# Similarity attention as one stepped stage, and expert distances by a small matrix, in a four-layer attention and expert kernel

### What is the reference?

```python
def _L0_xattn_ref(encoder_hc, decoder_hq, w_sim, b_sim, W_qv, b_qv):
    w1, w2, w3 = (w_sim[:d], w_sim[d:2 * d], w_sim[2 * d:])
    Sim = (encoder_hc @ w1)[:, :, None] + (decoder_hq @ w2)[:, None, :] + jnp.einsum('bid,bjd->bij', encoder_hc * w3, decoder_hq) + b_sim[0]
    A = jax.nn.softmax(Sim, axis=2)
    hq_hat = jnp.einsum('bij,bjd->bid', A, decoder_hq)
    Batt = jax.nn.softmax(jnp.max(Sim, axis=2), axis=1)
    hc_bar = jnp.einsum('bi,bid->bd', Batt, encoder_hc)[:, None, :]
    hc_hat = jnp.broadcast_to(hc_bar, encoder_hc.shape)
    feats = jnp.concatenate([encoder_hc, hq_hat, encoder_hc * hq_hat, encoder_hc * hc_hat], axis=-1)
    return feats @ W_qv + b_qv

def _L0_ffn_ref(hidden_states, Wp, bp, We, be, Vg):      # E = 8, TOP_K = 2
    xe = jnp.einsum('ti,eir->ter', x, Vg)
    proj = jnp.einsum('ter,eir->tei', xe, Vg)
    residuals = jnp.linalg.norm(x[:, None, :] - proj, axis=-1)
    rw = jax.nn.softmax(-residuals, axis=1)
    mask = rw > 1.0 / E          # or the largest alone, if no entry of any row is over 1/E; and only the two largest
    fw = rw * mask
    w = fw / fw.sum(axis=1, keepdims=True)
    pretrained_out = hidden_states @ Wp.T + bp
    return pretrained_out + einsum('te,teo->to', w, einsum('ti,eoi->teo', x, We) + be)

x = x + _L0_xattn_ref(_layernorm(x), ctx_1024, ...)
x = x + _L0_ffn_ref(_layernorm(x), ...)
```

### What was edited?

Loading, both norms and the similarity attention become one stage. It runs in 11 steps. In step i TensorE turns the normalised rows of sequence i+1, forms the scores of i, turns the softmax of i-1, attends for i-2 and projects i-3 through six of the eight blocks of W_qv. Every context has buffers of its own, so all loads are issued at the start, in order of use. The term `encoder_hc @ w1` becomes one more column of the score matmuls in place of a product on GpSimd. The softmax over rows is done for two groups of four sequences, and the last two blocks of W_qv are applied for a group when its part is known. The second norm follows each sequence's last addition.

In the gated stage the squared distance of x to its projection y = Vg^T x is computed as x.x + y.(Vg^T Vg - 2I)y. The 64x64 matrices Vg^T Vg - 2I of an expert pair form the diagonal blocks of V2. A second matmul with a two-column mask sums the products of an expert. Routing is done for two groups of four sequences, each with one power on GpSimd, and the first sequence's expert matmuls stand ahead of the flag. All weights are transposed at once, and the biases come from one 65-row matrix. The expert loop adds the base after the experts.

In the excerpt, lines of the gated stage that are only removed are left out.

```diff
-def layer_norm(core):
...
-            dve.wait_ge(self.rstd_ready.sem, b - 1)
+            dve.wait_ge(self.n_ready.sem, b - 1)
...
-def setup(core, io):
...
+    GB = NB // 2
+    STEPS = NB + 3
...
+        ctT = [st.sb(f"ctT{b}", [P, KD, KVP]) for b in range(NB)]
+        ctk = [st.sb(f"ctk{b}", [KT, NKT, D]) for b in range(NB)]
...
+                x(0, 0, 1)
+                core.load(sp, "sim", io)
+                x(1, 1, 2)
+                context(0)
+                x(2, 2, 4)
+                context(1)
+                x(3, 4, NB)
+                sp.dma_start(core.rows[:, :, :], io["rows"].partition_broadcast(P)).then_inc(rows_loaded.sem, 16)
+                context(2)
+                core.load(sp, "W_qv", io)
+                for b in range(3, NB):
+                    context(b)
+                core.load(sp, "gated", io)
...
+                norm.power(pool, 0)
+                norm.power(pool, 1)
...
+                for b in range(NB):
+                    if b + 2 < NB:
+                        norm.power(pool, b + 2)
+                    if b == 0:
+                        pool.wait_ge(rows_loaded.sem, 16)
+                    pool.wait_ge(norm.n_ready.sem, b + 1)
+                    pool.tensor_tensor(X[:, b, :], X[:, b, :], core.rows[0:S, B_QV, :], ALU.add).then_inc(bias_added.sem, 1)
+                for b in range(NB):
+                    norm_out.power(pool, b)
+                    norm_out.finish(pool, b)
...
+                def scores(b):
+                    bank = ps[b % 2]
+                    pe.wait_ge(ew_ready.sem, KD * (b + 1))
+                    pe.wait_ge(ctx_loaded[b].sem, 16)
+                    if b >= 2:
+                        pe.wait_ge(exp_ready.sem, b - 1)
+                        pe.wait_ge(m_ready.sem, b - 1)
+                    for k in range(KD):
+                        pe.matmul(bank[0:S, 0:KV], EW[b % 2][:, k, :], ctT[b][:, k, 0:KV], start=k == 0, stop=k == KD - 1)
+                    for k in range(KD):
+                        ins = pe.matmul(bank[0:S, KV:KV + 1], NT[:, k, token(b)], w["w_sim"][:, W1 + k:W1 + k + 1],
+                                        start=k == 0, stop=k == KD - 1)
+                    ins.then_inc(s_psum.sem, 1)
...
+                def project(b):
+                    unit_out(pe, ("a", b))
+                    pe.wait_ge(nhq_ready.sem, b + 1)
+                    unit_free(pe, ("o", b))
+                    for k in range(KD):
+                        pe.matmul(unit(("o", b))[0:S, 0:D], NT[:, k, token(b)], w["W_qv"][:, k, :], start=k == 0, stop=False)
+                    for k in range(KD):
+                        pe.matmul(unit(("o", b))[0:S, 0:D], HQ[b % 2][:, k, :], w["W_qv"][:, KD + k, :], start=False, stop=False)
+                    for k in range(KD):
+                        ins = pe.matmul(unit(("o", b))[0:S, 0:D], NHQ[b % 2][:, k, :], w["W_qv"][:, 2 * KD + k, :],
+                                        start=False, stop=k == KD - 1)
+                    ins.then_inc(unit_psum.sem, 1)
...
+                rows_turned(0)
+                pe.wait_ge(core.loaded["sim"], core.loads["sim"])
+                for i in range(STEPS):
+                    if i + 1 < NB:
+                        rows_turned(i + 1)
+                    if i in (NB, NB + 1):
+                        out_turned(i - NB)
+                    if i == NB + 2:
+                        out_turned(2)
+                        out_turned(3)
+                    if i < NB:
+                        scores(i)
+                    if 1 <= i <= NB:
+                        turn(i - 1)
+                    if 2 <= i <= NB + 1:
+                        attend(i - 2)
+                    if i == NB + 1:
+                        encoder(1)
+                    if i == NB + 2:
+                        decoded(4)
+                        decoded(5)
+                    if i == 3:
+                        pe.wait_ge(core.loaded["W_qv"], core.loads["W_qv"])
+                    if i >= 3:
+                        project(i - 3)
+                    if i in (3, 7):
+                        maxima(i // 4)
+                    if i in (4, 8):
+                        share(i // 4 - 1)
+                    if i == 5:
+                        encoder(0)
+                    if i in (6, 7):
+                        decoded(i - 6)
+                    if i == 8:
+                        decoded(2)
+                        decoded(3)
+                decoded(6)
+                decoded(7)
+                for b in range(4, NB):
+                    out_turned(b)
...
+                for i in range(STEPS):
+                    if i >= 4:
+                        projected(i - 4)
+                    if i in (4, 8):
+                        top(i // 4 - 1)
+                    if i in (7, 8):
+                        decoded(i - 7)
+                    if i == 5:
+                        taken(0)
+                    if i == 6:
+                        encoded(0)
+                    if i == 9:
+                        taken(1)
+                        decoded(2)
+                        decoded(3)
+                    if i < NB:
+                        maximum(i)
+                    if i + 1 < NB:
+                        weighted(i + 1)
+                    if i < NB:
+                        normalise(i)
+                    if i in (4, 8):
+                        shares(i // 4 - 1)
+                    if 2 <= i <= NB + 1:
+                        product(i - 2)
+                    if i == NB + 1:
+                        encoded(1)
+                    if i == NB + 2:
+                        decoded(4)
+                        decoded(5)
+                    if i + 2 < NB:
+                        norm.finish(dve, i + 2)
+                    if i + 3 < NB:
+                        begin(i + 3)
...
+                pool.memset(V2[:, :, :], 0.0).then_inc(v2_zeroed.sem, 1)
...
+                for g in range(2):
+                    group = slice(g * GB, (g + 1) * GB)
+                    pool.wait_ge(d2_ready.sem, g + 1)
+                    pool.tensor_tensor(R[:, group, :], R[:, group, :],
+                                       core.half[:, 0:GB * E].rearrange("s (b e) -> s b e", e=E),
+                                       ALU.pow).then_inc(root_ready.sem, 1)
...
+                for q in range(4):
+                    for k in range(KD):
+                        ins = pe.matmul(ps[2][:, q * P:(q + 1) * P], w["Vg"][:, k, q * P:(q + 1) * P],
+                                        w["Vg"][:, k, q * P:(q + 1) * P], start=k == 0, stop=k == KD - 1)
+                ins.then_inc(g_psum.sem, 1)
...
+                        ins = pe.matmul(ps[2 + b % 2][:, q * S:(q + 1) * S], V2[:, q, :], yT[b % 2][:, q, :], start=True,
+                                        stop=True)
+                    ins.then_inc(v_psum.sem, 1)
...
+                def lengths(b):
+                    pe.wait_ge(yv_ready.sem, b + 1)
+                    for q in range(4):
+                        at = (b % GB) * E + 2 * q
+                        ins = pe.matmul(ps[4 + b // GB][0:S, at:at + 2], YV[b % 2][:, q, :], core.halves[:, :], start=True,
+                                        stop=True)
+                    ins.then_inc(r_psum.sem, 1)
...
+                project(0)
+                project(1)
+                middle(0)
+                for b in range(NB):
+                    if b + 2 < NB:
+                        project(b + 2)
+                    if b + 1 < NB:
+                        middle(b + 1)
+                    lengths(b)
+                for q in range(4):
+                    experts(0, q)
+                pe.wait_ge(any_ready.sem, 2)
+                for g in range(2):
+                    ins = pe.matmul(ps[6][0:S, 0:1], core.ones[0:S, 0:S], any_over[:, g:g + 1], start=g == 0, stop=g == 1)
+                ins.then_inc(flag_psum.sem, 1)
+                pe.wait_ge(w_ready.sem, 1)
+                pe.transpose(ps[7][0:NB * E, 0:S], W[:, :, :].rearrange("s b e -> s (b e)"),
+                             core.ident[0:S, 0:S]).then_inc(wt_psum.sem, 1)
+                pe.wait_ge(wt_one.sem, 1)
+                pe.wait_ge(wt_ready.sem, 1)
+                base(0)
+                for b in range(1, NB):
                     for q in range(4):
+                        experts(b, q)
+                    base(b)
+                    turn(b - 1)
+                turn(NB - 1)
...
+                    dve.scalar_tensor_tensor(V2[at, :, at], core.ident[at, at].unsqueeze(1).broadcast_to([64, 4, 64]), -2.0,
+                                             ps[2][at, :].rearrange("p (q c) -> p q c", q=4)[:, :, at], ALU.mult,
+                                             ALU.add).then_inc(v2_ready.sem, 1)
...
+                def product(b):
+                    dve.wait_ge(v_psum.sem, b + 1)
+                    if b >= 2:
+                        dve.wait_ge(r_psum.sem, b - 1)
```

(164 more changed lines are left out.)

609 lines of the change are left out of this document (259 added, 350 removed).

### What does the profiler show before the change?

One profiled execution on the slowest core, in us unless ns is written; L12 is line 12 of the kernel. 1 busy time (PEld: TensorE's weight loads), 2 busy tenths in 40 slices (PEclk: granted clock), 3 DMA queues, 4 the chain that ended last, 5 costly groups with the idle time before them and its releaser, 6 DMA issues. The chain is left out here.

```text
span 1390.2 us, 22719 instructions
## 1 busy us (share of the span) xinstructions
PE 1163.6 (84%) x8294; PEld 824.1 (59%) x8294; DVE 643.0 (46%) x1873; ACT 504.3 (36%) x1470; POOL 236.5 (17%) x283
## 2 busy tenths in 40 slices
PE   3797799899999999973567699984999966985998
PEld 2675434445555555542344467754999954664998
DVE  3314545144554455555778568854222233333222
ACT  1313600234434443341345388960222213541221
POOL 3012212300000000003211212211222214320221
PEclk9888989999999999985699979985999985996999
DMA  4605000000000000000010133306988820009992
GB/s 140 207 25 200 23 0 1 21 11 12 12 12 1 12 12 1 1 1 22 3 31 22 52 85 75 79 19 243 356 327 316 275 66 1 3 20 343 333 334 81
DMA packets 30551, 131.20 MB, mean 94 GB/s; under 512 B 5422, under 2 KB 10486, under 8 KB 24582
## 3 DMA queue, kind: packets, MB, share of 16 engines
q1 hardware_dynamic: 26634, 118.74, 24.4%
q0 software_dynamic: 3808, 11.01, 2.9%
HBM read 122.69 MB, written 7.05 MB: 93 GB/s over the span
## 5 line engine op out<-in xcount | busy, mean ns | idle before, releaser
L2093 PEld LDWEIGHTS psum<-XT,gu 128*128 128x128 f32 x1540 | 182.7, 197 | 3.6 <-issue 1.9
L2093 PE MATMUL psum<-XT,gu 128*128 128x128 f32 x1540 | 183.2, 280 | 1.1 <-ACT XT L2281 1.1
L1039 ACT ACTIVATE A<-psum,neg_max 100x361 f32<-100x361 f32 x128 | 72.1, 563 | 192.3 <-DVE neg_max L958 192.3
L2248 DVE TENSOR_TENSOR H<-G,psum 128x256 f32<-128x256 f32 x70 | 29.5, 421 | 186.4 <-ACT G L2293 186.4
L2128 PE MATMUL psum<-wd,H 128*128 128x256 f32 x420 | 96.5, 379 | 0.0
L2293 ACT ACTIVATE G<-psum 128x256 f32<-128x256 f32 x70 | 26.8, 383 | 178.3 <-PE psum L2093 178.3
L951 DVE COPY V<-psum 121x512 f32<-121x512 f32 x48 | 33.2, 692 | 125.9 <-PE psum L864 125.9
L864 PE MATMUL psum<-Wv,ctT 128*121 128x512 f32 x192 | 90.3, 597 | 0.0
L856 PE MATMUL psum<-ctT,Wk 128*128 128x361 f32 x256 | 88.6, 473 | 0.0
L885 PEld LDWEIGHTS psum<-ident,A 100*121 100x121 f32 x384 | 56.3, 192 | 48.5 <-DVE A L967 28.1
L249 POOL TENSOR_TENSOR norm_rstd<-norm_mv,minus_half 100x1 f32<-100x1 f32 x48 | 27.7, 578 | 330.4 <-DVE norm_mv L242 330.4
(11 more groups left out here) (340 smaller groups left out, 2120.4 us busy)
## 6 DMA issues: line engine op xcount, KB each, us to landing
gu<-in_gu SPq DMA_DIRECT2D x35, 1408.0 KB, 8.4
wd<-in_down SPq DMA_DIRECT2D x35, 768.0 KB, 7.2
ctT<-in_ctT SPq DMA_DIRECT2D x32, 363.0 KB, 4.4
V<-in_ctv SPq DMA_DIRECT2D x8, 726.0 KB
ctk<-in_ctk SPq DMA_DIRECT2D x8, 363.0 KB
We<-in_We SPq DMA_DIRECT2D x1, 2048.0 KB
w<-in_w SPq DMA_DIRECT2D x2, 1024.0 KB, 12.5
rows_dram<-N SPq DMA_DIRECT2D x2, 800.0 KB
```

Source lines behind the costliest of these rows:

```text
L1039: act.activation(A[n % 4][:, 0:KV], ps[n % 4][0:S, 0:KV], ACT.Exp, bias=neg_max[:, n % 4:n % 4 + 1], accum_out=total[:, n % 4:n % 4 + 1]). ...
L2093: ins = pe.matmul(out, weights[:, k, :], XT[t % 2][:, k, :], start=k == 0, stop=k == KD - 1)
```

### What were the times without the change?

| | before |
|---|---|
| median of 3 runs | 1387.52 us |
| lowest, highest | 1385.43, 1394.42 us |
| profiled execution | 1391.91 us |
| span of its profile | 1390.2 us |
| mean granted TensorE clock | 0.904 |
| PE busy | 1163.6 us (84%) |
| DVE busy | 643.0 us (46%) |
| ACT busy | 504.3 us (36%) |
| POOL busy | 236.5 us (17%) |

### Did it help?

New time over old: 0.9643, so faster.

| | before | after |
|---|---|---|
| median | 1390.1 us (1385.43 to 1394.42) | 1339.49 us (1337.78 to 1339.89) |
| ratio, 95% interval | | 0.9643 (0.9613 to 0.9674) |
| profiled execution / span of its profile | 1391.91 / 1390.2 us | 1337.78 / 1336.0 us |
| loading, norms and similarity attention end | 119.9 us | 89.8 us |
| the gated stage lasts | 136.4 us | 117.6 us |

The change took off 50.6 us by the medians. The forecast took off 26.5 us (1387.5 to 1361), and 42.5 us at the low end of its range. The spans differ by 54.2 us: 30.1 in the similarity half, 18.8 in the gated half, 5.3 in code that did not change.

What follows compares the result with a forecast made beforehand. The prediction priced the similarity half by TensorE's work plus stalls, and the gated half by distances, routing and experts: 1387.5 - 18 - 10 = 1359.5 us, with 2 us allowed for a lower clock 1361 us, range 1345 to 1377.

Steps and rivals of the forecast that it cites:

- Both terms of the sum: Savings over the kernel before: 18 us in the similarity half and about 10 us in the gated half.
- an allowance of 2 us for a lower clock: Whole kernel: 2 us added because the granted clock may fall when the early gaps are filled.
- TensorE's work: Similarity half: TensorE has about 79 us of work, including about 4 us for added one-column score matmuls.
- Start and stalls: Similarity half: TensorE works from about 11 us, stalls some 6 us while steps fill and some 6 us at the end.
- The gated half: Gated stage: cheaper distances save 9 us, routing and experts net about 1 us; together about 10 us.
- Distances: Gated stage: 46.2 us become about 37 us, as smaller passes and a small matrix replace 64 wide passes.
- Routing gap: Gated stage: 20 us from last product to weights, not shrinking; GpSimd power over 32 columns estimated at 5 us.
- Experts behind the gap: Gated stage: 7 us of first-context experts fill the routing gap and come out of the 76.3 us that follow.
- The strongest way to the other side: First stage: steps cost 12 us instead of 8, clock falls to 0.71; 1391 us. Slower by over 1%: chance 0.03.

Runs made afterwards that it cites:

- run 346: Not a follow-up run: the words say that TensorE ran 346 passes in the first stage of the kernel before, busy for 77.0 us.

### Why was the prediction wrong?

The kernel gained 50.6 us (1390.1 to 1339.5 us) where 26 to 29 us were forecast (1361 us, range 1345 to 1377). The direction was right, and so was where the gain arises: work in the first stage's waits, and a cheaper distance. Both terms of the sum were too small, and the third, an allowance of 2 us for a lower clock, had the wrong sign.

**Main cause.** In the first stage TensorE lost most of its idle time and ran far less at the lower level of its clock. Between its first work at 6.4 us and the end of the stage it ran 380 passes in 69.6 us with 13.7 us idle; before it had run 346 passes in 77.0 us with 33.8 us idle, counted from 9 us on. The stage ends at 89.8 us in place of 119.9, which is 30 of the 50 us: 20 less idle, 7 less busy, and a start 2.6 us earlier than the 9 us. Known passes show the rate. Before, twelve attention passes took 2.72 us or 1.48 us by turns, and the one-column passes behind the softmax over rows ran at a granted clock of 0.50. After the change sixteen of these took 1.84 us:

```profile
42.61 2.72 PE L491 MATMUL psum<-AT,ctk 121*128 121x100 f32 x12
...
46.77 1.48 PE L491 MATMUL psum<-AT,ctk 121*128 121x100 f32 x12
...
52.78 2.72 PE L491 MATMUL psum<-AT,ctk 121*128 121x100 f32 x12
...
70.37 6.99 PE L504 MATMUL psum<-beta,N 100*128 100x1 f32 x32 [0.26 <-DVE beta L409]
```

The idle time went first of all with the early start, the norms inside the stage, the two softmax groups and the own buffers: with these kept and only the W_qv products put back behind the attention of all sequences, it was 15.9 us. But that run was busy for 82.8 us. Two parts of the change were taken away singly:

- The order of the products. With the W_qv products put back, the stage ended at 105.1 us, and the same 381 passes were busy for 82.8 us in place of 69.6. 13.2 of the 15.4 us lost are slower passes, 2.2 are waits. The first stage scatters by 4.3 us with the same code (89.8 to 94.1 us in four profiles), so the loss is 11 to 15 us; the medians say 14.5 us.
- A buffer for each context. With two context buffers in place of eight (and the load of W_qv moved ahead of the third context) the stage ended at 104.7 us: 8.6 us more idle, 6.4 us more busy. The in-order queue holds the next load behind a buffer that comes free two steps later. By the medians this kernel lost 19.9 us.

Each costs about 15 us. Both together were not taken away, and no run has the early start alone, so the 30 us can't be split into exact shares. What all the rest of the stepped stage (early start, norms inside, own buffers, two softmax groups) gives without the new order is 14.8 us (119.9 to 105.1).

**The step that failed: TensorE's work.** The prediction took TensorE's busy time of before, 77 us, as the price of the work, added 4 us for new passes and took 2 off for the rest, and got 79 us. The measured 69.6 us was for more passes. Busy time holds the rate at which the passes ran. The rows of before showed it: for the norm a granted clock of 0.71, for the whole stretch 0.86. A busy time read at 0.86 had to be priced again at the clock of a stretch without gaps, which turned out as 1.00 from 37 us to 80 us. This is 9.4 of the 12.2 us by which the forecast end of the stage (102 us) was late; the earlier start gave 4.6, and 1.7 more idle time took off some.

The prediction also reckoned with a clock that falls when gaps are filled, and allowed 2 us for it. The runs show the opposite: the granted clock was 1.00 over 43 us of unbroken work, and with the products put behind it was 0.56 from 50 us to 61 us, right behind steps with waits. The Trainium skill, page "TensorE: Matmul & The Clock Gate", section "Part 1: The HAM clock gate", puts it so: "the default state is throttled, and activity releases the throttle." The traces agree in direction, with 1.00 against 0.56; the price of 13.2 us comes from the run with the products put behind. Which wait lowers the rate stays open: with two buffers TensorE waited 1.55 us at 54 us and ran on at the upper level.

**Start and stalls.** TensorE was put at work from 11 us on; it began at 6.4 us, because the first sequence's rows come in a transfer of their own and VectorE starts on them at 2.96 us. 12 us of stalls were forecast (6 at the start, 6 at the end), 13.7 us measured. This step was right in its total, but 9.3 us lay at the start and 4.4 at the end.

**The gated half: 10 us forecast, 18.8 us measured.** The new gated stage alone, behind the old first stages, gained 16.7 us (1387.97 to 1371.26 us), and its stage was as long as in the full change (117.3 against 117.6 us). So it stands by itself.

- Distances: forecast to last 37 us, and they lasted 33.9, 3.1 less. With the old distances put back into the new stage they took 44.0 us, so 10.1 us are theirs. The 9 us forecast came near this partly by luck. The 46.2 us that it started from held 2.4 us in which TensorE had nothing left to do (its last pass of the distances ended at 163.6 us, and the stretch was read up to 166 us). By passes alone the forecast saved 7 us. Of its terms, the 64 two-column passes took 7.0 us in place of 8.6, the projections 16.3 in place of 17.2, and the small matrix 3.8 in place of 2.
- Routing gap: 20 us forecast, 19.2 measured up to the second context's experts, 0.8 less. For the same reason it was 16.4 us before and not 14; in the sum the two readings cancel. The one large piece was right: the GpSimd power over 32 columns took 5.45 us where 5 were estimated.
- Experts behind the gap: this term was mis-sized most. It was forecast as 76.3 - 7 = 69.3 us and lasted 64.6, 4.7 less. The first context's experts were counted as 7 us, but one context less behind the gap is 8.8 us of the old loop. With those experts put behind the weights the stage was 6.2 us longer. And the forecast left the loop's time for a context unchanged, but it is 8.34 us in place of 8.77, 3 us over seven contexts. Of the 0.43 us, 0.26 are the base product and its bias (1.30 us in place of 1.56), and about 0.1 is the transpose of the weights, which each context had before and which is now done once. No run takes these edits apart.

**The rest.** 5.3 us of the span's difference lie behind both changed stages, in code that did not change. This is not a gain of the change that any run shows: with the same code there, that part took between 1128.6 and 1138.8 us in the profiles of the eight kernels. In its softmax attention the same 1527 passes took 131.9 us at a granted clock of 0.92 and 139.8 us at 0.86. What sets the clock there from run to run stays open.

**The strongest way to the other side**, steps of 12 us and a clock of 0.71, did not come. From one context's scores to the next it is 6.1 to 6.3 us in the first three steps, with waits, and 6.3 to 7.8 us later, when the products are in the steps too. From 37 us on TensorE finds the next piece ready each time.

### What carries over to other kernels?

Don't take TensorE's busy time over as the price of work that is moved: look at the granted clock of its stretch and at the length of a known pass in it, and price the passes again for the stretch they go to. Filling short waits with work of another step paid mostly by the rate of all the passes around them (13.2 us) and little by the waits themselves (2.2 us).

When steps are interleaved more deeply, a buffer comes free later, and an in-order queue holds every later load behind it. The Trainium skill, page "Trainium Kernel Development and Optimization", section "Best Practices", advises to double-buffer so that transfers overlap with computation; here two buffers, with this order of loads, made the stage 15 us longer than one for each context.

Measure a gap from the last instruction of the limiting engine to its next one, not from a round number. Here the 2.4 us between 163.6 and 166 us cost the sum nothing, but they made the distances look 2.4 us dearer than they were.

Before a single stage is credited with a few us, look at the same stage in other profiles of the same code: the first stage scattered by 4.3 us here, the gated stage by 1.0 us.

### What was unexpected in the hardware?

In the first 29.5 us after the change the granted clock reads 1.00, and yet four score passes of 361 columns take 2.7 us, the time of the lower level; from 37 us on they take 1.38 us. With the same first stage in front of the old gated stage the column reads 0.85 from 6.4 us to 29.5 us, and 1.00 after the change, while busy time is 14.32 and 13.78 us. At the beginning of a span the length of a known pass says more than the column of the clock:

```profile
10.00:29.50 19.50, 12.65 (x46) 8.41 (x46) 9.18 (x34) 3.70 (x11) 3.70 (x6) 1.00 0.98 271
```

The power on GpSimd is dear by the element: 0.56 us for 1 column, 1.64 us for 8 (before) and 5.45 us for 32, as these groups of the trace after show:

```profile
L199 POOL TENSOR_TENSOR out_rstd<-out_mv,minus_half 100x1 f32<-100x1 f32 x8 | 4.5, 560 | 24.1 <-DVE out_mv L192 24.1
...
L726 POOL TENSOR_TENSOR R<-R,half 100x32 f32<-100x32 f32 x2 | 10.9, 5448 | 32.0 <-DVE R L849 32.0
```
